# Rows of 1,032 bytes in the sorted table of a graph attention kernel, in place of rows padded to 1,088

## The chip, the core and the metric

The kernel runs on one core of a Trainium2 chip. The metric is the device time of one execution in microseconds. Engines are named as in the profile: PE (TensorE; PEld is its weight load), DVE (VectorE), ACT (ScalarE), POOL (GpSimd) and SP (SyncE, which here issues transfers).

## The reference

A graph of 6,250 nodes with 128 features and 206,250 edges (100,000 drawn, their reverses, one loop per node) passes through two residual layers. Cut to what matters:

```python
h = relu(layernorm(x))
x = x + gcn(h, edge_index, ...)         # weights, symmetric degree norm, sum over dst, layer norm, relu
h = relu(layernorm(x))
q = h @ Wq + bq                         # one row per node
k = edge_attr @ Wk + bk                 # one row per edge
v = edge_attr_n2 @ Wv + bv              # one row per edge
dst = edge_index[0]                     # here: the edge's src, in no order
score = einsum(q[dst], k) * scale       # 4 heads
attn = softmax of score over the edges of one node
x = x + segment_sum(v * attn, dst) @ Wo + bo
```

The attention layer groups edges by a key in which they don't lie sorted, so the kernel sorts its own copy of the edge rows.

## The kernel before

`kv` is an input of 206,250 rows of 1,024 bytes: 128 float32 of edge attributes for the keys and 128 for the values. The kernel copies them, in the order of their node, into a table in DRAM, `table_s`, whose rows have `ROW` = 272 float32 (1,088 bytes): 256 of `kv`, a one (`ONE_AT`), the node's number (`KEY_AT`) and 14 that nothing reads for a result.

The work goes through blocks with a barrier between them. In the sort (`scatter_block`) DVE, PE and ACT rank the edges over `STEPS` = 202 steps of 1,024 edges (8 streams of 128), in the shadow of which the first layer is also computed. A ring in SBUF, `ring`, has `KRING` = 3 slots of 8 rows per partition. For each step, `load_rows` brings 1,024 rows of `kv` into a slot with two transfers, POOL writes the node numbers beside them (L559), and `scatter_rows` writes the slot to `table_s` with 8 indirect transfers of 128 rows each, to the places that ACT has written:

```python
eng.dma_start(m["ring"][:, u, first:end, 0:2 * D], rows[...]).then_inc(loaded[u], 16)          # L546
pool.tensor_copy(m["ring"][:, v, at:STREAMS, KEY_AT:KEY_AT + 1], m["sources"][...])             # L559
pool.indirect_dma_start(out=m["table_s"], out_offset=...(ap=m["place"][0:n, i, k:k + 1], axis=0),
                        in_=m["ring"][0:n, u, k, :], in_offset=None).then_inc(m["rows_sent"][u], 16)  # L571, L572
```

POOL scatters 112 of the 202 steps in the sort, 24 in the node stage (`nodes_block`, the second layer norm, queries and the matrices `G`), and the last 66 in the attention layer. The table has two parts: the rows of the first 136 steps and those of the others. SP issues the ring loads up to the node stage, and waits for a slot's scatters before it loads the slot again. In the attention layer POOL issues them itself. Among the scatters of the sort POOL also gathers rows of 512 bytes of another table (`key_rows`, L717), which PE's work on the first layer waits for.

The attention layer (`layer1_block`) goes over 196 blocks of 32 nodes for each part. SP loads the sorted rows of a block into a ring `kv_rows` of 8 slots: 768 rows (two slots) for a unit of the first part, 384 for one of the second. It waits until the sums (`add_up`, L1605) of the unit that used these slots are done:

```python
sp.dma_start(m["kv_rows"][:, u:u + wide, :, :].rearrange("p u c w -> p (u c) w"),
             in_partitions(m["table_s"][bass.ds(at, wide * SGE), :])).then_inc(m["l1_loaded"][u], 16)   # L1524
```

Six rows (or three) that follow each other in DRAM go to one partition. PE turns the keys (L1587), multiplies them with `G` (L1578), turns the weights (L1596) and sums the values (L1605); DVE makes a one-hot of the node numbers (L1056) and reduces maxima, ACT copies and takes exponentials. While the first part is summed, POOL scatters the second: 8 steps per 23 units, each scatter behind a wait for `l1_summed`. The second part is summed when all is scattered.

Later the ring's memory serves as `x_again`, the node features of the output, [128, 50 x 128] float32, and before the sort it holds weights and counts.

Of the kernel before, what the change touches and what calls it, by code (L numbers as in the profile page):

```python
# [20 lines left out]
F32 = mybir.dt.float32  # L21
I32 = mybir.dt.int32
# [6 lines left out]
P = 128  # L29
D = 128  # L30
# [8 lines left out]
NT = TILES + TILES % 2  # L39
# [30 lines left out]
HC = 16  # L70
HOT_STEPS = COLS // HC

ROW = 272
ONE_AT = 2 * D
KEY_AT = 2 * D + 1
STREAMS = 8
KRING = 3
STEPS = -(-USED // STREAMS)
# [1916 lines left out]
def gnn_kernel(nc, x, src, dst, kv, W_lin, W_gcn, b_gcn, gamma, beta, Wq, bq, Wk, bk, Wv, bv, Wo, bo, out):  # L1995
    m = dict(x=x, kv=kv, out=out, keys={"dst": dst, "src": src})
# [3 lines left out]
    m["table_k"] = nc.dram_tensor("table_k", (E + P, 2), F16).ap()  # L2000
    m["table_s"] = nc.dram_tensor("table_s", (E + sum(PART_PADS), ROW), F32).ap()
    m["x_dram"] = nc.dram_tensor("x_dram", (NT * P, D), F32).ap()
# [3 lines left out]
    with ExitStack() as whole:  # L2006
        def place(stack, name, shape, dt=F32):
            return stack.enter_context(nc.sbuf_tensor(name, shape, dt))
# [8 lines left out]
        for name, shape, dt in (  # L2017
                ("ident", [P, P], F32), ("ones", [P, P], F32), ("iota_n", [P, P], F32), ("iota_h", [P, P], F32), ("headmask", [P, HEADS], F32),
                ("out_b", [P, P], BF16), ("wvo", [P, HEADS * D], F32), ("bvo", [P, D], F32), ("used_i", [P, 1], I32),
                ("wkT", [P, D], F32), ("hT", [P, 2, P], F32),  # L2020
                ("at_si", [P, UNITS + REST], I32), ("tile_si", [P, USUAL + REST], I32), ("node_s", [P, USUAL + REST], F32),
                ("ring", [P, KRING, STREAMS, ROW], F32), ("sources", [P, STEPS, STREAMS], F32), ("place", [P, STEPS, STREAMS], I32)):
            m[name] = place(whole, name, shape, dt)
        early = ("W_lin", "W_gcn", "Wk", "Wv", "Wo")
        m["w"] = {n: place(whole, f"w_{n}", [P, D if n not in ("bq", "bk", "bv") else 1]) for n in m["arg"] if n not in early}

        with ExitStack() as front:
# [5 lines left out]
            with ExitStack() as sorting:  # L2033
# [15 lines left out]

                x, work, acc = (m[n][:, :, :].rearrange("p t d -> p (t d)") for n in ("xres", "work", "acc"))  # L2050
                parts = m["parts"][:, :, :, :].rearrange("p t k d -> p (t k d)").bitcast(F32)
                ring = m["ring"][:, :, :, :].rearrange("p u c w -> p (u c w)")

                def column_at(t, i, dt=F32):
                    return t[:, i * COLS:(i + 1) * COLS].bitcast(dt) if dt is not F32 else t[:, i * COLS:(i + 1) * COLS]
# [36 lines left out]
                m["iota_s"] = parts[:, 5 * COLS:5 * COLS + max(PART_EXTRA)]  # L2092
                m["pad_rows"] = parts[:, 6 * COLS - 2 * ROW:6 * COLS - ROW].rearrange("p (a w) -> p a w", a=1)
                m["iota_t"] = parts[:, 5 * COLS + max(PART_EXTRA):5 * COLS + max(PART_EXTRA) + STILES]
                at = 5 * COLS + max(PART_EXTRA) + STILES
                m["below"], m["members"], m["whole_eights"] = (parts[:, at + i:at + j] for i, j in ((0, P), (P, P + GROUPS_T + P // 8), (P + GROUPS_T + P // 8, P + GROUPS_T + P // 4)))
                assert at + P + GROUPS_T + P // 4 <= 6 * COLS - 2 * ROW
                m["temps"] = [column_at(acc, 0), column_at(acc, 1), column_at(parts, 3)]
# [35 lines left out]
            m["key_bias"], m["bias_q"], m["bias_c"] = free[:, at:at + HEADS], free[:, at + HEADS:at + 2 * HEADS], free[:, at + 2 * HEADS:at + 2 * HEADS + 1]  # L2134
            m["query_bias"] = free[:, at + 3 * HEADS:at + 4 * HEADS]
            nodes_block(nc, m)
        m["x_again"] = m["ring"][:, :, :, :].rearrange("p u c w -> p (u c w)")[:, 0:NT * D].rearrange("p (t d) -> p t d", d=D)
        with ExitStack() as back:
            for name, shape, dt in (
                    ("agg", [P, STILES, VW], F32), ("kv_rows", [P, SLOTS, SGC, ROW], F32), ("G", [P, GSLOTS, P], F32),  # L2140
                    ("others", [P, OTHERS, 2 * SGC, P], BF16), ("kT", [P, 2, SGE], F32), ("ex", [P, 2, SGE], F32), ("exT", [P, 2, SGE], F32),
# [32 lines left out]
```

## Time and profile before

| | |
|---|---|
| median of 3 runs | 3505.69 us (3501.95 to 3508.09) |
| profiled execution, its own time | 3501.35 us |
| its span, first to last instruction | 3499.6 us |
| busy: PE, DVE, ACT, POOL | 77%, 68%, 54%, 58% |
| moved by DMA | 751.16 MB, mean 215 GB/s |
| mean granted TensorE clock | 0.882 of 2.4 GHz |

The page has the busy share of each engine over the span, and in 40 slices of it, the DMA queues with packets, bytes and share of time, and the groups of instructions with their busy time and the idle time before them. q0 holds what POOL issues (scatters, gathers, its ring loads), q1 what SP issues, q10 what ACT issues. A DMA share is the mean over 16 DMA engines, so a queue's share times 16 times a stretch is the time that its packets took. A releaser is what ended an idle time; "issue" means that the engine waited for nothing that the profile shows.

### The profile page before, as it was taken

The numbers are of one execution on the slowest core, as the hardware profiler recorded it, in microseconds if no ns is written. First come the engines' busy times: TensorE is split into PE (matmuls) and PEld (weight loads), VectorE is DVE, ScalarE is ACT, GpSimd is POOL, SyncE is SP. The second block draws the span as 40 slices with busy tenths as digits, with TensorE's granted clock in tenths as the row PEclk, the third lists the DMA queues.
The fourth block names the chain that finished last, engine by engine and source line by source line (L and its number), as shares of the span: only waits on it lengthen the run. The fifth ranks groups of instructions, "written<-read, shape, count | busy, mean of one in ns | idle before, by whom it ended". The sixth has DMA issues, their size and how long they took to land. (4 is left out here: it accounts for less than half of the span.)

```text
span 3499.6 us, 63748 instructions
## 1 busy us (share of the span) xinstructions
PE 2702.0 (77%) x20446; PEld 1961.3 (56%) x20446; DVE 2393.4 (68%) x4642; ACT 1884.1 (54%) x6125; POOL 2046.0 (58%) x2015
## 2 busy tenths in 40 slices
PE   3446666888877878770650889989989989999998
PEld 2124443555544545440430677777777777888887
DVE  7799989999887878862950444444444445888876
ACT  0234448888777777750540444444444445666663
POOL 2486548888888888886877676666666671000000
PEclk7556667999999999995675999999999999999999
DMA  3254333555555555556786899889989997777761
GB/s 87 101 182 142 122 100 132 167 171 171 176 177 177 174 179 187 170 182 203 246 291 223 303 324 324 304 310 324 322 303 314 318 321 241 227 221 222 222 189 37
DMA packets 407660, 751.16 MB, mean 215 GB/s; under 512 B 47612, under 2 KB 283322, under 8 KB 407334
## 3 DMA queue, kind: packets, MB, share of 16 engines
q1 hardware_dynamic: 284774, 442.41, 40.7%
q0 software_dynamic: 96160, 291.60, 22.6%
q10 hardware_dynamic: 26400, 13.11, 1.3%
q8 instruction: 168, 2.75, 0.3%
q14 instruction: 158, 1.29, 0.1%
HBM read 500.87 MB, written 246.06 MB: 213 GB/s over the span
## 5 line engine op out<-in xcount | busy, mean ns | idle before, releaser
L571 POOL DMA_INDIRECT table_s<-ring,place x1612 | 1808.8, 1122 | 726.5 <-issue 400.3
L1056 DVE SCALAR_TENSOR_TENSOR others<-kv_rows,iota_h 128x768 bf16<-128x768 f32 (+1 forms) x392 | 296.3, 756 | 493.6 <-DMA kv_rows<-table_s 493.2
L644 ACT ACTIVATE row_base<-row_base 128x196 f32<-128x196 f32 x1414 | 495.8, 355 | 216.0 <-DVE row_base L740 216.0
L1605 PE MATMUL bank<-kv_rows,exT 128*128 128x129 f32 x3576 | 485.1, 282 | 22.1 <-DVE agg L1712 21.7
L1578 PE MATMUL bank<-kT,G 128*128 128x512 f32 (+2 forms) x1192 | 475.0, 507 | 0.3 <-ACT kT L1633 0.3
L1605 PEld LDWEIGHTS bank<-kv_rows,exT 128*128 128x128 f32 x3576 | 441.6, 196 | 41.1 <-DVE agg L1712 40.2
L1640 ACT COPY exT<-bank 128x384 f32<-128x384 f32 x596 | 267.8, 483 | 358.3 <-PE bank L1596 356.2
L1633 ACT COPY kT<-bank 128x384 f32<-128x384 f32 x596 | 272.2, 484 | 349.3 <-PE bank L1587 347.6
L1587 PE MATMUL bank<-ident,kv_rows 128*128 128x128 f32 x1788 | 290.6, 281 | 196.5 <-DMA kv_rows<-table_s 196.0
L1001 PE MATMUL bank<-parts,work 128*128 128x384 bf16 x2401 | 434.8, 333 | 0.0
L683 ACT CAST work<-bank 128x392 bf16<-128x392 f32 x784 | 353.6, 501 | 143.2 <-PE bank L982 131.6
L1587 PEld LDWEIGHTS bank<-ident,kv_rows 128*128 128x128 f32 x1788 | 210.3, 142 | 303.7 <-DMA kv_rows<-table_s 213.9
L1649 ACT ACTIVATE ex<-bank,shift 128x384 f32<-128x384 f32 (+1 forms) x400 | 292.4, 731 | 89.7 <-DVE shift L1692 89.3
L982 PE MATMUL bank<-xres 128*128 128x98 bf16 x3136 | 252.0, 213 | 109.1 <-ACT work L683 74.0
L1682 DVE TENSOR_REDUCE gmax<-bank 128x1 f32<-128x384 f32 (+1 forms) x400 | 300.0, 750 | 42.6 <-PE bank L1578 31.9
L1001 PEld LDWEIGHTS bank<-parts,work 128*128 128x128 bf16 x2401 | 231.5, 100 | 142.7 <-issue 14.1
L982 PEld LDWEIGHTS bank<-xres 128*128 128x128 bf16 x3136 | 176.1, 100 | 197.2 <-ACT work L683 139.5
L740 DVE TENSOR_TENSOR row_base<-bank,among_all 128x784 f32<-128x784 f32 x202 | 195.8, 970 | 126.4 <-PE bank L896 84.1
L859 DVE TENSOR_TENSOR xres<-iota_l,edge_keys 128x2048 bf16<-128x2048 f16 x196 | 238.8, 1218 | 46.5 <-PE bank L982 43.1
L644 ACT ACTIVATION_READ_ACCUMULATOR row_base<-row_base 128x1 f32 x1414 | 268.2, 190 | 0.0
L1596 PE MATMUL bank<-ident,ex 128*128 128x128 f32 x1788 | 261.2, 273 | 1.7 <-ACT ex L1649 1.6
L896 PE MATMUL bank<-among_all,not_before 128*128 128x392 bf16 x808 | 193.2, 358 | 74.8 <-DVE row_base L740 68.5
(302 smaller groups left out, 3911.8 us busy)
## 6 DMA issues: line engine op xcount, KB each, us to landing
kv_rows<-table_s SPq DMA_DIRECT2D x196, 816.0 KB
ring<-in_kv SPq DMA_DIRECT2D x278, 512.0 KB
kv_rows<-table_s SPq DMA_DIRECT2D x204, 408.0 KB, 4.1
ring<-in_kv POOLq DMA_DIRECT2D x124, 512.0 KB, 6.6
table_s<-ring,place POOLq DMA_INDIRECT x1612
G<-G_dram SPq DMA_DIRECT2D x400, 64.0 KB
G_dram<-gst ACTq DMA_DIRECT2D x50, 256.0 KB, 4.6
x_dram<-xres SPq DMA_DIRECT2D x5, 640.0 KB, 8.1
```

Source lines behind the costliest of these rows:

```text
L571: pool.indirect_dma_start(out=m["table_s"], out_offset=bass.IndirectOffsetOnAxis(ap=m["place"][0:n, i, k:k + 1], axis=0), in_=m["ring"][0: ...
L644: last = nc.scalar.activation(at, at, ACT.Identity, accum_out=m["place_f"][:, i % 2, h * STREAMS // 2 + k:h * STREAMS // 2 + k + 1])
L683: nc.scalar.copy(m["blocks"][:, t % 2, :, at:at + 4 * GN].rearrange("p h (g w) -> p g h w", w=GN), m["bank"][4 + e % 2][:, 0:4 * GW].rearr ...
L982: last = pe.matmul(m["bank"][4 + e % 2][:, g * GW:(g + 1) * GW], m["hot_l"][:, k, x * 4 + g, :], m["hot_w"][:, k, x * 4 + g, :], start=(g ...
L1001: last = pe.matmul(out, m["blocks"][:, t % 2, h, :], m["parts"][:, h, :, :].rearrange("p k d -> p (k d)"), start=False, stop=(h == TILES - 1))
L1056: return dve.scalar_tensor_tensor(out=out, in0=keys.to_broadcast(shape), scalar=first_node, in1=iota.to_broadcast(shape), op0=ALU.subtract ...
L1578: last = pe.matmul(out[:, first:end], m["G"][:, ring(n, GSLOTS), :], keys[:, first:end], start=False, stop=True, skip_group_check=True)
L1587: last = pe.transpose(turned[e % TURNS][:, j * P:(j + 1) * P], m["kv_rows"][:, slot(n) + h, j, 0:D], m["ident"][:, :])
L1605: last = pe.matmul(out, m["exT"][:, of, j * P:(j + 1) * P], m["kv_rows"][:, slot(n) + h, j, D:D + VW], start=(h == 0 and j == 0), stop=(h ...
L1633: nc.scalar.copy(m["kT"][:, of, :], turned[e % TURNS][:, 0:SGE]).then_inc(m["copied"], 1)
L1649: nc.scalar.activation(m["ex"][:, :, :].rearrange("p h e -> p (h e)")[:, of * SGE:(of + wide) * SGE], of_scores(n), ACT.Exp, bias=m["shift ...
L1682: dve.tensor_reduce(gmax, of_scores(n), AX_X, ALU.max).then_inc(m["reduced"], 1)
```

## The change

A row has 258 float32: 256 of `kv`, the one and the node's number, 1,032 bytes. Rows lie 1,032 bytes apart in `table_s`, in the ring and in `kv_rows`. The ring's 6,192 float32 per partition would be fewer than the 6,400 that `x_again` takes of it, so the memory is placed as `ring_flat` with 6,400, and the ring is a view of its start. The number of loads, scatters and rows stays.

```diff
-ROW = 272
+ROW = 258
...
-                ("ring", [P, KRING, STREAMS, ROW], F32), ("sources", [P, STEPS, STREAMS], F32), ("place", [P, STEPS, STREAMS], I32)):
+                ("ring_flat", [P, NT * D], F32), ("sources", [P, STEPS, STREAMS], F32), ("place", [P, STEPS, STREAMS], I32)):
             m[name] = place(whole, name, shape, dt)
+        m["ring"] = m["ring_flat"][:, 0:KRING * STREAMS * ROW].rearrange("p (u c w) -> p u c w", u=KRING, c=STREAMS)
...
-                ring = m["ring"][:, :, :, :].rearrange("p u c w -> p (u c w)")
+                ring = m["ring_flat"][:, :]
...
-        m["x_again"] = m["ring"][:, :, :, :].rearrange("p u c w -> p (u c w)")[:, 0:NT * D].rearrange("p (t d) -> p t d", d=D)
+        m["x_again"] = m["ring_flat"][:, :].rearrange("p (t d) -> p t d", d=D)
```

## Rows read from the trace of the kernel before

**Rows 1.** Per stretch: busy PE, PEld, DVE, ACT, POOL; PEclk, DMA share, GB/s.

```profile
600.00:1500.00 900.00, 753.87 (x6175) 469.00 (x6174) 768.37 (x1226) 692.92 (x2805) 729.77 (x665) 0.96 0.52 175
1640.00:1925.00 285.00, 110.79 (x355) 65.01 (x355) 153.28 (x223) 90.27 (x266) 221.39 (x218) 0.63 0.78 251
1945.00:2900.00 955.00, 862.33 (x6204) 695.23 (x6203) 443.73 (x910) 463.04 (x912) 641.12 (x697) 0.98 0.91 316
2945.00:3400.00 455.00, 448.38 (x3460) 381.07 (x3459) 369.61 (x1221) 296.65 (x809) 0.00 (x0) 0.99 0.78 225
```

**Rows 2.** POOL's groups, 600 to 1600 us: busy, mean ns, idle before.

```profile
L571 POOL DMA_INDIRECT table_s<-ring,place x643 | 744.4, 1158 | 184.1 <-issue 164.4 <-PE bank L896 15.8 <-POOL ring L559 2.7
L559 POOL COPY ring<-sources 128x8 f32<-128x8 f32 x81 | 42.0, 519 | 0.2
L717 POOL DMA_INDIRECT key_rows<-table_k,starts x21 | 23.3, 1107 | 6.4 <-issue 5.5 <-PE bank L982 0.9
```

**Rows 3.** POOL's groups, 1640 to 1925 us.

```profile
L571 POOL DMA_INDIRECT table_s<-ring,place x192 | 211.7, 1103 | 55.0 <-issue 55.0
```

**Rows 4.** PE's groups, 1945 to 2900 us.

```profile
L1587 PE MATMUL bank<-ident,kv_rows 128*128 128x128 f32 x1092 | 175.8, 284 | 71.0 <-DMA kv_rows<-table_s 70.5 <-ACT exT L1640 0.5
```

**Rows 5.** Waits, 1945 to 2900 us: total us, times, longest.

```profile
DVE others L1056 <- DMA kv_rows<-table_s: 457.8, 178, 6.1
...
POOL table_s L571 <- PE bank L1605: 200.2, 112, 5.4
```

**Rows 6.** Waits of SP's queue, 1930 to 2916 us.

```profile
SPq L1524 <- PE bank L1605: 720.2, 187, 10.5
```

**Rows 7.** Instructions of the tile `table_s`: ns min/median/max, first and last start.

```profile
L571 POOL DMA_INDIRECT table_s<-ring,place x1612: 909/972/4600, 133.3 to 2915.8; - x180
...
L1524 SPq DMA_DIRECT2D kv_rows<-table_s x400: 332/342/9583, 1925.4 to 3395.4; - x134
```

**Rows 8.** POOL in order of time from 122 us: start, us, what.

```profile
122.95 0.42 POOL L706 MEMSET ring<- 128x384 f32 x1 [99.68 <-POOLq L482]
...
133.28 1.18 POOL L571 DMA_INDIRECT table_s<-ring,place  x1 [8.37 <-ACT place L647]
```

**Rows 9.** Waits of SP's queue, 600 to 1600 us.

```profile
SPq L546 <- DMA table_s<-ring,place: 909.4, 79, 13.9
```

**Rows 10.** DMA queues and issues, 1945 to 2900 us.

```profile
DMA packets 95042, 301.60 MB, mean 316 GB/s; under 512 B 15988, under 2 KB 39404, under 8 KB 94953
...
q1 hardware_dynamic: 52593, 164.26, 50.9%
q0 software_dynamic: 42360, 136.18, 39.2%
...
kv_rows<-table_s SPq DMA_DIRECT2D x183, 816.0 KB
ring<-in_kv POOLq DMA_DIRECT2D x124, 512.0 KB, 6.6
...
table_s<-ring,place POOLq DMA_INDIRECT x508
ring<-in_kv POOLq DMA_DIRECT2D x1, 384.0 KB, 4.9
ring<-in_kv POOLq DMA_DIRECT2D x1, 42.0 KB, 7.6
```

**Rows 11.** DMA queues, 1640 to 1925 us: packets, MB, share.

```profile
q10 hardware_dynamic: 26400, 13.11, 15.4%
```

**Rows 12.** DMA queues, 600 to 1500 us.

```profile
q0 software_dynamic: 28048, 80.87, 24.1%
```

**Rows 13.** SP in order of time, from 175 us.

```profile
184.88 0.50 SPq L633 DMA_DIRECT2D table_k<-parts  x1
```

**Rows 14.** DMA queues, 189 to 192 us.

```profile
q1 hardware_dynamic: 317, 0.95, 78.6%
```

**Rows 15.** PE's groups, 2945 to 3400 us.

```profile
L1587 PE MATMUL bank<-ident,kv_rows 128*128 128x128 f32 x606 | 99.6, 273 | 6.5 <-DMA kv_rows<-table_s 6.5
```

## The prediction

> **What bounds the kernel now.** I read the time stage by stage first [rows 1]. Four stretches matter. In the sort (600 to 1500 us) the DMA engines are busy for 0.52 of the time, while PE, DVE and POOL are each above 0.8. In the node stage (1640 to 1925) POOL is busy for 221 of 285 us. In the first half of the attention layer (1945 to 2900) the DMA share is 0.91, the highest of the kernel. In its second half (2945 to 3400) PE works 448 of 455 us and the DMA share is 0.78.
>
> Rows of 1,088 bytes are written in the first three stretches and read in the last two, so the question is in which of them a byte costs time. For the sort I read POOL's groups [rows 2]: in 1000 us its busy time is 744.4 + 42.0 + 23.3 = 809.7 us and its idle time 190.7, of which 169.9 is "issue", the gap between one indirect DMA and the next. POOL is full there, and what fills it is the number of scatters. In the node stage it is the same: 192 scatters, 211.7 us busy and 55.0 us of such gaps [rows 3].
>
> In the attention layer's first half PE's transposes of the keys (L1587) stood still for 71.0 us, 70.5 of them for the load of sorted rows [rows 4], and DVE's one-hot before them for 457.8 us [rows 5]. SP asks for such a load as soon as PE's sums free a slot (720.2 us of its time there is that wait [rows 6]), so the rest of the delay is time in the DMA engines. POOL isn't the limit there: it waits 200.2 us for PE's sums (L1605), by which its scatters are paced [rows 5]. This stage runs from SP's first load at 1925.4 to POOL's last scatter at 2915.8 [rows 7], 990 us, and here a saved byte can become time.
>
> **The change part by part.**
>
> Memset, POOL and the node numbers. The memset of the ones shrinks from 384 to 48 columns. It took 0.42 us, and POOL waited 8.37 us for the first places after it [rows 8]: nothing, and without that cover at most 0.4 us. POOL's scatters stay 1,612 in number. Does a shorter row make one cheaper for POOL? The gathers of 512-byte rows (L717) took 1,107 ns and the scatters of 1,088-byte rows 1,158 ns in the same stretch [rows 2]. 576 bytes less came with 51 ns less, so 56 bytes would give at most 5 ns of 1,158, or 5 us over the 1,088 scatters before layer 1. I take nothing, since the spread of such spans is larger. The new view of the ring (`ring_flat`) issues no instruction; tiles behind the ring and behind `kv_rows` lie lower by 512 and 1,856 bytes, which costs nothing that a row shows.
>
> Waits on transfers in the sort. SP waits there for the scatters before it loads a ring slot, 909.4 us in all [rows 9], but POOL shows no wait for a loaded slot: the load has about two steps of cover. A scatter that lands sooner or a little later is hidden.
>
> The transfers of layer 1. From 1945 to 2900 SP asked for 183 loads of 816 KB (768 rows each) and POOL for 508 scatters of 128 rows [rows 10]. That is 140,544 rows read and 65,024 written, 205,568 rows. Each loses 56 bytes: 11.51 MB of the 301.60 MB moved, 3.8%. The 126 ring loads and the G loads stay. In engine time, the two main queues took 50.9% + 39.2% of 16 x 955 = 15,280 us, so 13,767 us. For the price of a byte I compare queues with short and long packets. q10 moved 26,400 packets, 13.11 MB, in 0.154 x 16 x 285 = 702 us: 26.6 ns for 497 bytes [rows 11]. q0 in the sort: 28,048 packets, 80.87 MB, 3,470 us, 123.7 ns for 2,883 bytes [rows 12]. The slope is 0.041 ns a byte. Against q1 of layer 1 (147.9 ns for 3,123 bytes) it is 0.046. So 11.51 MB are worth 470 to 530 us of engine time, 3.4 to 3.9% of 13,767. If the stage follows the work of the DMA engines, its 990 us shrink by 34 to 38 us; I use 36.
>
> Two things take some back. The share is 0.91, not 1: 0.91 x 36 = 33 us. And 1,032 is no multiple of 64 as 1,088 is, so scattered rows no longer start and end on such multiples in DRAM, and the rows of the 126 ring loads land between them in SBUF. No row shows the price of that for rows of 1 KB. The nearest says nothing: between 189 and 192 us the store of `table_k`, asked for at 184.88 us [rows 13] with 6,444 bytes a partition, is in flight (a mean of 3.0 KB where ring loads alone have 1 KB), and q1's 317 packets took 37.7 us for 0.95 MB [rows 14], 0.040 ns a byte all in, against 0.047 for q1 in layer 1 [rows 10]. From above I bound it by a whole further packet of 512 bytes, 26.6 ns, for each scattered row. A gain is excluded, as no row is split into fewer pieces. I take 1 ns for each of 65,024 + 63,914 rows, near the lower end because that store is the nearest: 129 us of engine time, 0.9%, and 0.91 x 9 = 8.5 us of the stage.
>
> The Trainium skill, DMA: Bandwidth & Descriptors, "How a descriptor splits into AXI transactions", counts beats of 32 bytes and makes an unaligned read begin at the 256-byte boundary below. By my estimate from it a read of 6,528 bytes takes 207 beats on average and one of 6,192 takes 197, a scattered row 37 and 36, and the sum would be about 26 us instead of 33; no row here counts beats.
>
> Sum: -33 + 8.5 = -24 us. In the second half PE is full and a load half as large is in time; its waits for rows are 6.5 us in 455 [rows 15]: nothing.
>
> **The rivals.**
>
> It is hidden anyway. PE is busy for 862 of 955 us, and only 71 us of its idle time is a wait for rows. If the late loads are late because POOL's bursts (1 MB of ring loads in each step) come in front of them and not because the engines are full, the rows are late as before, the share falls from 0.91 to 0.88, and the time is 3505 us. For it: the share leaves 9% idle. Against it: the burst itself gets shorter, and DVE waits in 178 of 183 units [rows 5].
>
> Rows off the 64-byte raster cost more than the bytes bring. One mechanism, in the scatter's writes in layer 1: the first and the last piece of each row become partial writes. It decides from 470 / 65,024 = 7.2 ns for a scattered row. At half of a 512-byte packet, 13.3 ns, it is 865 us or 6.3% of the engine time, less 3.6% saved: 2.7% x 0.91 x 990 = +24 us, so 3530. At the full 26.6 ns it is +80 us. For it: the writes are the only transfers whose edges now share a 64-byte piece with another row. Against it: the 6,444-byte store [rows 14], though it has few edges for its bytes. The Trainium skill, Collectives: The Full Stack, "Rules for kernel authors", asks for buffers aligned to 32 bytes to keep the hardware from read-modify-write, which three of four rows would break; no run here shows such a cost yet.
>
> More than the sum. A load that lands 5% sooner behind a burst that is 5% shorter may save the wait twice. The cap is PE's whole wait, 71.0 of 955, 74 us in the stage; half of it is -37, at 3469.
>
> **How the numbers follow.** The profiled execution took 3501.35 us, 1.75 more than its span, and lies 4.3 below the median of the three runs. The saving of 24 us taken from the median gives 3505.7 - 24 = 3482 us, or 3477 for an execution like the profiled one. Chances: the forecast 0.55 (3470 to 3495), more than the sum 0.07, hidden 0.20, raster 0.18. A measurement of this kernel can tell about 0.2%, 7 us. The first two cases are faster, 0.62; hidden is within 0.2%, 0.20; raster is slower, 0.18. The range reaches down to 3463, past most of the case of more, and up to 3520, through the hidden case and about half of the raster's: some 0.13 are left out.
>
> **What would show it.** Right: the stretch from the first load of sorted rows to the last scatter 20 to 30 us shorter; PE's wait at L1587 below 50 us there; DMA share still about 0.9; the sort, the node stage and the second half each within 3 us; bytes 205,568 x 56 lower in the stage. Hidden: the same waits at a share of 0.88. Raster: fewer bytes but q0's share of time higher per packet, PE's wait above 71 us, and POOL's wait for PE longer. The prediction is also wrong if a scatter's span on POOL moves from 972 ns at the median [rows 7], for then the sort and the node stage move by 1.1 us for each ns.

## The result and the profile after

The change made the kernel slower: 3522.31 us at the median of 8 runs against 3503.71, a ratio of 1.0058 with a 95% interval of 1.0041 to 1.0076. The forecast was 24 us faster; some 20 us (0.58%) were lost.

The profiled execution has a span of 3517.0 us. By stretch, in the columns of [rows 1]:

```profile
600.00:1500.00 900.00, 753.25 (x6153) 467.59 (x6152) 765.73 (x1222) 690.77 (x2801) 729.36 (x666) 0.96 0.53 170
1640.00:1925.00 285.00, 108.43 (x355) 62.62 (x354) 153.25 (x222) 89.67 (x266) 222.48 (x218) 0.64 0.79 247
1945.00:2900.00 955.00, 847.37 (x6096) 685.41 (x6095) 438.10 (x895) 453.30 (x898) 627.50 (x684) 0.98 0.88 298
2945.00:3400.00 455.00, 447.85 (x3448) 380.34 (x3447) 363.92 (x1190) 294.00 (x797) 0.00 (x0) 0.99 0.74 214
```

The sort and the node stage are as they were. In the attention layer's first half less was moved (298 GB/s for 316), the DMA share fell to 0.88, and PE did 6,096 matmuls where it had done 6,204. The instructions of `table_s` mark where that stage begins and ends, as in [rows 7]:

```profile
L571 POOL DMA_INDIRECT table_s<-ring_flat,place x1612: 956/972/4602, 131.6 to 2932.1; - x180
L1524 SPq DMA_DIRECT2D kv_rows<-table_s x400: 332/342/10077, 1925.7 to 3412.6; - x134
```

From 1925.7 to 2932.1 it took 1006.4 us, 16 more than before; from there to the end 584.9 us passed, before 583.8. So 16.0 of the 17.4 us by which the span grew lie in this stage. PE's transposes of the keys from 1945 to 2900, as in [rows 4], and the waits, as in [rows 5]:

```profile
L1587 PE MATMUL bank<-ident,kv_rows 128*128 128x128 f32 x1075 | 174.0, 285 | 87.8 <-DMA kv_rows<-table_s 87.4 <-ACT exT L1640 0.2
```

```profile
DVE others L1056 <- DMA kv_rows<-table_s: 447.2, 172, 6.0
...
POOL table_s L571 <- PE bank L1605: 215.1, 107, 5.8
```

PE waits 87.4 us for sorted rows where it waited 70.5. The waits of PE's transposes, before and after (total us, times, longest):

```profile
PE bank L1587 <- DMA kv_rows<-table_s: 70.5, 64, 2.5
```

```profile
PE bank L1587 <- DMA kv_rows<-table_s: 87.4, 64, 2.5
```

PE waits at about one load in three, as often as before and longer. The DMA queues there, as in [rows 10]:

```profile
DMA packets 93259, 285.00 MB, mean 298 GB/s; under 512 B 15649, under 2 KB 38561, under 8 KB 93172
...
q1 hardware_dynamic: 51486, 153.22, 48.4%
q0 software_dynamic: 41686, 130.66, 39.7%
```

q1's packets got shorter (143.6 ns each, from 147.9), q0's did not (145.5 from 141.4), though they carry fewer bytes. Together they took 13,462 us of engine time for 179 loads of sorted rows, 75.2 us a load, and before 13,767 us for 183, 75.2 too. The engines have no more to do for a load and more idle time, and PE waits longer for rows all the same. What makes a load late is then not the engines' work alone, on which the prediction's sum was built.

### The profile page after: what moved, and what is told of

Same layout as the page of the kernel before. It is cut to its first block and busy times, and to the rows that moved or that the text cites. A ratio compares the mean times of both kernels' runs of the same rounds, so it can differ in the third digit from the quotient of the medians.

```text
span 3517.0 us, 63748 instructions
## 1 busy us (share of the span) xinstructions
PE 2694.9 (77%) x20446; PEld 1960.3 (56%) x20446; DVE 2395.9 (68%) x4642; ACT 1881.1 (53%) x6125; POOL 2042.9 (58%) x2015
## 5 line engine op out<-in xcount | busy, mean ns | idle before, releaser
L571 POOL DMA_INDIRECT table_s<-ring_flat,place x1612 | 1807.0, 1121 | 746.6 <-issue 400.1
L1605 PE MATMUL bank<-kv_rows,exT 128*128 128x129 f32 x3576 | 485.5, 282 | 20.6 <-DVE agg L1712 20.4
L1605 PEld LDWEIGHTS bank<-kv_rows,exT 128*128 128x128 f32 x3576 | 442.9, 196 | 37.7 <-DVE agg L1712 36.7
L1587 PE MATMUL bank<-ident,kv_rows 128*128 128x128 f32 x1788 | 291.5, 281 | 214.0 <-DMA kv_rows<-table_s 213.6
L1587 PEld LDWEIGHTS bank<-ident,kv_rows 128*128 128x128 f32 x1788 | 211.3, 142 | 321.0 <-DMA kv_rows<-table_s 231.2
L1578 PEld LDWEIGHTS bank<-kT,G 128*128 128x128 f32 x1192 | 197.5, 193 | 95.5 <-issue 94.8
```

The costliest lines, as they stand in the source:

```text
L571: pool.indirect_dma_start(out=m["table_s"], out_offset=bass.IndirectOffsetOnAxis(ap=m["place"][0:n, i, k:k + 1], axis=0), in_=m["ring"][0: ...
L1578: last = pe.matmul(out[:, first:end], m["G"][:, ring(n, GSLOTS), :], keys[:, first:end], start=False, stop=True, skip_group_check=True)
L1587: last = pe.transpose(turned[e % TURNS][:, j * P:(j + 1) * P], m["kv_rows"][:, slot(n) + h, j, 0:D], m["ident"][:, :])
L1605: last = pe.matmul(out, m["exT"][:, of, j * P:(j + 1) * P], m["kv_rows"][:, slot(n) + h, j, D:D + VW], start=(h == 0 and j == 0), stop=(h ...
```

## The experiments

Each was timed in 5 rounds against the kernel before on the same chip. The ratio is to it, with its 95% interval.

**One place at a time.** A row has two ends, where its bytes begin and where they stop. An end is on a raster of 32 bytes if its address is a multiple of 32, and off it otherwise. Three theories of what costs: the ends of the scattered rows in DRAM (1), of the ring's rows in SBUF (2), of `kv_rows` in SBUF (3). Each run moves one of the three by 8 or 16 bytes in the kernel before and leaves the bytes.

```diff
...
+m["ring"] = m["ring_flat"][:, 2:2 + KRING * STREAMS * ROW].rearrange("p (u c w) -> p u c w", u=KRING, c=STREAMS)
```

> The kernel before with rows of 1,088 bytes, but the ring in SBUF begins 8 bytes further, so that every row of it is written by the ring loads and read by the scatters at 8 past a multiple of 64; the table in DRAM and kv_rows stay as they were. Theory 1 (edges of scattered rows in DRAM): within 0.2% of the kernel before. Theory 2 (edges of the ring's rows in SBUF): slower by 0.9 to 1.4%, that is the 18 us of the changed kernel and the saved bytes (some 15 to 33 us) together. Theory 3 (edges of kv_rows in SBUF): within 0.2%.

1.002 (1.0003 to 1.0038): at the edge of what can be told.

```diff
...
+m["kv_rows"] = m["kv_flat"][:, 2:2 + SLOTS * SGC * ROW].rearrange("p (u c w) -> p u c w", u=SLOTS, c=SGC)
```

> The kernel before with kv_rows 8 bytes further in SBUF, so that the loads of sorted rows land at 8 past a multiple of 64 and PE and DVE read from there; the ring and the table stay. Theory 3 (edges of kv_rows in SBUF, or PE's reads of them): slower by 0.9 to 1.4%. Theories 1 and 2: within 0.2%.

1.0007 (0.9991 to 1.0023): nothing.

```diff
-pool.indirect_dma_start(out=m["table_s"], ...
+pool.indirect_dma_start(out=m["table_q"], ...
...
-nc.scalar.copy(m["place"][:, i, :], m["place_f"][:, i % 2, :])...
+nc.scalar.activation(m["place"][:, i, :], m["place_f"][:, i % 2, :], ACT.Identity, bias=m["ones"][:, 0:1], scale=float(ROW // 4))...
...
+m["table_q"] = nc.dram_tensor("table_s", ((E + sum(PART_PADS)) * ROW // 4 + 4, 4), F32).ap()
+m["table_s"] = m["table_q"].rearrange("e w -> (e w)")[4:4 + (E + sum(PART_PADS)) * ROW].rearrange("(e w) -> e w", w=ROW)
```

> The kernel before with the table in DRAM 16 bytes further (the scatter's index counts pieces of 16 bytes, which ACT works out while it writes the places), so that every scattered row begins and ends at 16 past a multiple of 64 and the loads of sorted rows begin there; SBUF stays. Theory 1 (edges in DRAM): slower by 0.9 to 1.4%, the attention layer's first half 30 to 50 us longer with the same bytes, the rest unchanged. Theories 2 and 3: within 0.2%.

1.0096 (1.0069 to 1.0124). Theory 1 holds; 2 and 3 can't carry the loss. The same edit with 16 and with 8 floats in place of 4 is the control and the raster:

> Control of the shifted table: rows of 1,088 bytes, the table 64 bytes further, the index worked out by ACT in the same way. Rows begin at multiples of 64 as before. All theories: within 0.2% of the kernel before. If it is slower, the index work and not the place of the rows made the table 16 bytes further slow.

1.0002 (0.9984 to 1.002).

> As the control, with the table 32 bytes further: rows of 1,088 bytes begin and end at 32 past a multiple of 64. If the raster in DRAM is 32 bytes: within 0.2% of the kernel before. If it is 64: slower by about 1%, as at 16 bytes (34 us).

1.0006 (0.9989 to 1.0022). The index work costs nothing that can be told, and the raster in DRAM is 32 bytes.

**Writes or reads.** The table is shifted by 16 bytes for the scatters and not for the loads, and the other way round; `table_r` is what SP's loads read. In both, the rows stand 16 bytes further in `kv_rows`, where PE and DVE read them as `kv_at`.

```diff
+m["table_s"], m["table_r"] = (flat[i:i + (E + sum(PART_PADS)) * ROW].rearrange("(e w) -> e w", w=ROW) for i in (4, 0))
...
-...m["kv_rows"][:, slot(n) + h, j, 0:D]...
+...m["kv_at"][:, slot(n) + h, j, 0:D]...
```

> The table 16 bytes further for the scatters, but the loads of sorted rows begin 16 bytes earlier, at multiples of 64 (the rows then stand 16 bytes further in kv_rows, and PE and DVE read them there). If the scatters' edges cost (writes): slower by about 1% like the table 16 bytes further. If the start of the loads costs (reads): within 0.2%.

1.0101 (1.0081 to 1.012).

> The counterpart: the scatters write rows at multiples of 64, the loads of sorted rows begin 16 bytes before such a multiple (kv_rows as in the run before). Writes: within 0.2%. Reads: slower by about 1%.

1.0007 (0.9993 to 1.002). It is the writes. PE's transposes of the keys from 1945 to 2900 with the writes shifted, and the last scatter:

```profile
L1588 PE MATMUL bank<-ident,kv_flat 128*128 128x128 f32 x1046 | 170.3, 286 | 96.2 <-DMA kv_flat<-table_s 95.7 <-ACT exT L1641 0.2
```

```profile
L572 POOL DMA_INDIRECT table_s<-ring,place x1612: 901/970/4602, 133.3 to 2960.8; - x180
```

and with the reads shifted:

```profile
L1588 PE MATMUL bank<-ident,kv_flat 128*128 128x128 f32 x1086 | 173.9, 283 | 76.8 <-DMA kv_flat<-table_s 76.2 <-ACT exT L1641 0.2
```

With the same bytes as before, writes off the raster raise PE's wait for loads from 70.5 to 95.7 us, though the loads themselves begin on it. The wait is that of one execution, and executions differ: the table 32 bytes further, level with the kernel before by its ratio, was profiled in one of 3514.06 us with 82.0 us of it. POOL's queue with the writes shifted:

```profile
q0 software_dynamic: 40626, 130.81, 39.5%
```

That is 148.6 ns a packet for 141.4 before. By the records of packets the scatters' own, of four rows, took 175 ns for 170; the ring loads' of 4,096 bytes in the same queue took 209 for 197, as they do in the changed kernel. So part of the price lies in packets, and most of that part in other transfers than the writes that cause it. The page counts the same bytes read from HBM (500.87 MB) as before: if ends are read back, this count doesn't show it.

**The price of a byte, and of an end.** One number is changed, `ROW`, to 264, 288, 260 and 266 float32.

> The changed kernel with rows of 1,056 bytes, 33 x 32: every row begins at a multiple of 32, every other one at a multiple of 64; 6.6 MB fewer than before in the attention layer's first half. If 32 bytes are the raster and bytes count: faster by 0.3 to 0.6%. If 64 bytes are the raster (theory 1 to 3 alike): half of the edges cost, between -0.1% and +0.3%. If bytes count for nothing and 32 is enough: within 0.2%.

0.9967 (0.9953 to 0.9982): 32 bytes fewer on the raster bring 0.33%.

> The kernel before with rows of 1,152 bytes, 18 x 64: every row on the raster, 64 bytes more. If the attention layer's first half follows the bytes as the rows of 1,056 bytes showed (0.33% for 32): slower by 0.6 to 0.7%. If the bytes are hidden: within 0.2%.

1.0076 (1.0052 to 1.0101): 64 bytes more cost 0.76%. Both make about 0.011% for a byte of a row.

> The changed kernel with rows of 1,040 bytes, 65 x 16: every row has exactly one end off a multiple of 32 in DRAM, where 1,088 at 16 bytes further has two and 1,032 has three halves on average. If each such end costs alike (0.5% each, from 1.0% for two) and bytes bring 0.04% for each byte less in a row (0.33% for 32): between 0.0 and +0.2%. If a row off the raster costs as a whole, whichever of its ends is off: +0.5%. If bytes alone counted: faster by 0.5%.

1.0009 (0.9993 to 1.0024): with 48 x 0.011 = 0.53% of bytes, one end a row costs some 0.6%. (The 0.04% in the expectation is for one float32; for a byte it is 0.01%.)

> Rows of 1,064 bytes, 133 x 8: the raster of the changed kernel's rows, 24 bytes fewer than before. Bytes bring 0.25%. If an end off the raster costs 0.5% wherever it lies: 1.5 ends, 0.75%, so slower by 0.5%. If ends at 8 bytes cost more than at 16, as the changed kernel's 1.2% suggests: slower by 0.9 to 1.0%.

1.0056 (1.0041 to 1.0071): with 0.26% of bytes, 1.5 ends cost 0.8%, 0.55% for one. In rows of 1,064 bytes ends at 8 bytes cost no more than ends at 16.

**The ring's rows in the changed kernel**, 1,088 bytes apart again, and the same with rows of 1,056 bytes:

```diff
+PITCH = 272
...
+m["ring"] = m["ring_flat"][:, :].rearrange("p (u c w) -> p u c w", u=KRING, c=STREAMS)[:, :, :, 0:ROW]
```

> The changed kernel (rows of 1,032 bytes in DRAM) with the ring's rows 1,088 bytes apart in SBUF, at multiples of 64. If the ring's place costs what it did alone (0.2%): slower than the kernel before by 0.4%, where the changed kernel is slower by 0.58%. If it costs nothing: 0.58%.

1.0081 (1.0057 to 1.0106): not faster than the changed kernel, the interval overlaps its own.

> Rows of 1,056 bytes in DRAM and the ring's rows 1,088 bytes apart in SBUF. If 32 bytes are the raster in SBUF too: the same as with the ring at 1,056, faster than the kernel before by 0.2 to 0.45%. If 64 are, half of the ring's cost goes: faster by 0.4 to 0.5%.

0.996 (0.994 to 0.9979), level with `ROW` = 264 alone. So the ring's place in SBUF, at the edge of telling when tried alone, isn't confirmed as a cost.

**An earlier request.** If the stage waits because transfers complete late, and not because the memory is full, loads that are asked for one unit earlier hide it.

```diff
-SLOTS = 8
+SLOTS = 10
```

with two semaphores of the node stage taken for the new slots, and the tiles `rl`, `mx`, `gmax`, `mnew`, `drop`, `shift` and `decay` placed in memory of `sources`, to make room.

> The kernel before with 10 slots of sorted rows in place of 8, so that SP asks for a load one unit (5 us) earlier; some small tiles lie in memory that is free by then. If late loads are a matter of when they complete: PE's 71 us of waits go, faster by 1.5 to 2%. If the DMA engines are full (share 0.91): faster by 0.1 to 0.5% at most, PE's waits stay above 50 us.

0.9604 (0.9591 to 0.9616), a median of 3366.28 us, twice the gain that was expected.

> The changed kernel with 10 slots. If the edges of scattered rows make transfers complete later without taking the memory's time: the loss goes, level with the kernel before with 10 slots or faster by the bytes. If they take throughput: still slower than that kernel by 0.4 to 0.8%.

0.9605 (0.9592 to 0.9617).

> Rows of 1,056 bytes with 10 slots. Completion: PE's waits gone as in the two others, level with them. Throughput: faster than the kernel before with 10 slots by 0.3%, as with 8 slots.

0.9604 (0.9592 to 0.9617). With 10 slots these three row sizes are level: neither 56 bytes nor 1.5 ends a row change anything that can be told. Two more runs test the tiles' place and the shifted writes:

> The kernel before with 8 slots and only the small tiles moved (the maxima, shifts and reciprocals of the attention layer lie in memory of the sort). If the slots made the 4.0%: within 0.2%. If the tiles' place did: faster by up to 4%.

0.9999 (0.9987 to 1.0011): the slots did it, not the tiles' place.

> The table 16 bytes further in DRAM, rows of 1,088 bytes, 10 slots. If the writes off the raster only delay what waits on transfers: level with the kernel before with 10 slots, 0.96 of the kernel before. If they take throughput: slower than that by 0.5 to 1%, since the DMA share is at 1.00 there.

0.9633 (0.9617 to 0.9648): of the 1.0% that these writes cost, 0.3% is left, which is neither of the two outcomes expected. From 1945 to 2750 us DVE's one-hots wait 223.2 us for loads there, and 65.7 us in the kernel before with 10 slots; PE's transposes wait 1.5 us. The loads still come later, and the earlier request hides most of it.

Stretches of the kernel before with 10 slots, in the columns of [rows 1], then PE's keys and POOL's scatters in the first of them:

```profile
1945.00:2750.00 805.00, 804.50 (x6055) 662.65 (x6053) 449.13 (x889) 436.74 (x890) 637.64 (x681) 1.00 1.00 365
2945.00:3200.00 255.00, 255.00 (x1979) 217.14 (x1978) 211.90 (x699) 169.93 (x467) 0.00 (x0) 1.00 0.75 222
```

```profile
L1605 PE MATMUL bank<-kv_rows,exT 128*128 128x129 f32 x2136 | 267.9, 276 | 0.0
...
L1587 PE MATMUL bank<-ident,kv_rows 128*128 128x128 f32 x1068 | 179.3, 282 | 0.5 <-ACT exT L1640 0.5
```

```profile
L571 POOL DMA_INDIRECT table_s<-ring,place x1612: 903/972/4598, 132.7 to 2783.1; - x180
L1524 SPq DMA_DIRECT2D kv_rows<-table_s x400: 332/342/7377, 1924.4 to 3260.7; - x134
```

and the changed kernel with 10 slots:

```profile
1945.00:2750.00 805.00, 804.50 (x6052) 662.75 (x6050) 450.05 (x890) 437.02 (x890) 632.96 (x681) 1.00 1.00 352
...
2945.00:3200.00 255.00, 255.00 (x1979) 217.13 (x1977) 212.06 (x699) 169.85 (x466) 0.00 (x0) 1.00 0.72 213
```

The sums before, from 1945 to 2900 us:

```profile
L1605 PE MATMUL bank<-kv_rows,exT 128*128 128x129 f32 x2193 | 294.1, 286 | 21.7 <-DVE agg L1712 21.4
```

PE's wait for rows is gone in both, PE is full at a granted clock of 1.00 (2.4 GHz; before 0.98), and the stage takes 2783.1 - 1924.4 = 859 us, 132 less than in the kernel before. Some 96 us of that are PE's waits of 71.0 us (L1587) and 21.7 us (L1605) in 955, brought to 990 us; L1605 also went from 286 ns to 276 on the mean, some 22 us. The other 14 us are not assigned.

What the trace shows of completion: for each load asked for from 1945 to 2890 us (to 2740 with 10 slots) I took the time from the request to the start of DVE's one-hot, from the end of the load's last packet to that start, and from one request to the next, out of the records of packets and instructions. Means in us:

| kernel | request to one-hot | last packet to one-hot | between requests |
|---|---|---|---|
| before | 6.79 | 0.56 | 5.24 |
| table 64 bytes further (control) | 6.88 | 0.55 | 5.24 |
| reads off the raster | 6.83 | 0.59 | 5.27 |
| writes off the raster | 6.99 | 0.84 | 5.50 |
| rows of 1,032 bytes | 6.78 | 0.79 | 5.34 |
| rows of 1,056 bytes | 6.65 | 0.54 | 5.13 |
| before, 10 slots | 7.90 | 1.06 | 4.52 |
| 1,032 bytes, 10 slots | 7.93 | 1.31 | 4.52 |

Where the scattered rows of this table lie off the raster, a load is usable some 0.25 us later after its last packet, at 8 slots and at 10; with rows of 1,032 bytes and 10 slots this ends in nothing. Rows of 1,040 and 1,064 bytes have 0.68 and 0.71 us there. The table 32 bytes further has 0.65 us in the execution of 3514.06 us, so differences of 0.1 us say little.

In the changed kernel the packets end about as much sooner, so the mean from request to one-hot is unchanged. The mean hides where it counts. For the 64 loads that PE waited for, the last packet came 7.01 us after the request before and 6.94 after, and the one-hot started 0.85 and 1.19 us behind it. For the others the last packet came after 5.80 and 5.46 us. Time was saved where nobody waited, and added where PE did. The late loads are mostly those behind POOL's bursts: on the mean its queue moved 1.5 MB between their request and their one-hot, in both kernels, and 0.6 to 0.7 MB for the others.

The Trainium skill, DMA: Bandwidth & Descriptors, "Queues, rings and completion order", says that the write that raises a transfer's semaphore lands only after every earlier write of that DMA engine, across its queues; by that a load would wait for scatters that are still being written. The delay in the table agrees with it; which write a semaphore waited for isn't in the trace, so this link is argued and not shown.

## Why the prediction was wrong

**The step that failed** is the one from the waits of PE and DVE for loads to "so the rest of the delay is time in the DMA engines", with its conclusion that the stage follows their work. The share of 0.91 was read as the limit. But the engine time for a load, which the sum had 2.7% lower, stayed at 75.2 us, and the stage grew by 16 us. With 10 slots the same engines moved 365 GB/s in place of 316, and the rows' bytes cost nothing. The stage was a loop: SP asks for a unit's rows only when PE has summed the unit four before it, and the rows were needed about as soon as they came, 6.79 us later. There a delay counts, of whatever kind, where it meets one of the 64 loads that PE waits for. DVE's waits at 178 loads, which the prediction held against the hidden case, didn't show that. The row that said so was at hand: SP's 720.2 us of waiting for PE's sums [rows 6], which was used only as proof that the request came at once.

**The terms.** Bytes: the direction was right, the size was not. The sum had 36 us for 56 bytes, 21 for 32; rows of 1,056 bytes brought 0.33%, 12 us. The rows' ends: taken as 8.5 us for the scattered rows and those of the ring loads together, near the lower bound. Measured, two ends a row are 1.0%, 35 us, all from the scatters; the changed kernel's 1.5 ends would be 0.8%, 28 us. The choice rested on the store of `table_k`, whose rows of 6,444 bytes ran at full rate by packets. It was the wrong witness twice: it has few ends for its bytes, and much of the cost isn't in packets, least of all in those of the rows written.

**The rivals.** The one of rows off the raster named the place (the scatters' writes in layer 1), the sign and nearly the time (3530). It was wrong in two points: the raster is 32 bytes and not 64; and its whole price was to be longer packets of the scatters, where measured the engines idle more. The 32 bytes agree with the rule that the prediction cited from the Trainium skill, Collectives: The Full Stack, "Rules for kernel authors": 1.0096 at 16 past a multiple of 32, 1.0006 at 32. The rival "It is hidden anyway" had the other half: the late loads are mostly those behind POOL's bursts, and the share fell to its 0.88. It was wrong in that bytes do count, 0.33% for 32 on the raster, and the ends were missing from it.

**What held.** POOL's scatter stayed at 972 ns, the sort at 1,155 ns a scatter by its mean (1,158 [rows 2]), the first load at 1925.7 us (1925.4), the second half unchanged, SBUF's places without a cost that could be confirmed. All three signs named for the raster case came out: q0's time for a packet 145.5 ns for 141.4, PE's wait 87.4 us, above 71, and POOL's wait for PE 215.1 us for 200.2.

**Still open.** By 56 bytes at 0.011% and 1.5 ends at 0.53% the changed kernel should lose 0.2%; it lost 0.58% (0.41 to 0.76). Rows of 1,064 bytes, on the same raster of 8, fit the sum and lost 0.56%: from them down to 1,032 the bytes brought nothing. The ring does not account for it (1.0081 with it aligned), nor did `kv_rows` cost anything when moved in the kernel before (1.0007). The tiles that lie lower behind `kv_rows` were not tried by themselves.

## What to carry to other kernels

Before a byte is priced, look at how far ahead a transfer is asked for: where the request waits for the consumer to free a buffer and the consumer waits for the transfer, a DMA share of 0.9 need not mean full engines, and one more buffer may be worth more than any saving of bytes. Here two more slots took 4.0% off, where the best row size took 0.33%. Rows that are scattered to DRAM should begin and end at multiples of 32 bytes: here 1,056 beat 1,088 and 1,032 while PE still waited for transfers.

## What was not expected of the hardware

Writes that begin and end off a multiple of 32 bytes in DRAM cost 1.0% of the kernel (1.0101, 1.0081 to 1.012) at a lower DMA share (0.89 for 0.91). Their own packets hardly show it (175 ns for 170), those of the ring loads in the same queue do (209 for 197). Reads that begin off it cost nothing that can be measured (1.0007, 0.9993 to 1.002). And a DMA share of 1.00 came with 365 GB/s for rows of 1,088 bytes and with 352 GB/s for rows of 1,032 at the same pace of PE, and it was 1.02 with 10 slots and the table 16 bytes further: the share doesn't tell how much more the engines could move.
